# Routing for a mixture of experts: tile and row of each slot found separately, with small matrix multiplies in place of a sort over all tokens

### Which function is being tuned?

```python
h = x @ W.T + s[idx] * ((x @ A[idx].T) @ B[idx].T)
logits = h @ gate_w.T
_, sel = top_k(sigmoid(logits), 4)
w = take(softmax(logits), sel); w = w / w.sum()
cw_large[t, sel] += w ;  cw_small[t, sel // 2] += w
large = sum_e cw_large[:, e] * (silu(h @ Wg[e]) * (h @ Wu[e])) @ Wd[e]
small = sum_c cw_small[:, c] * (silu(h @ cWg[c]) * (h @ cWu[c])) @ cWd[c]
out = x + large + 0.05 * small
```

### What was edited?

For each group, the key of a slot is split into its row (low 7 bits) and an (expert, parity) number, one of 64. VectorE marks the latter in a one-hot of 64 columns for each of the 4 choices (`mark`), and TensorE multiplies these marks with the row marks (`sum_marks`), giving for each group 64 x 512 sums, which ScalarE copies to SBUF as f16. TensorE also sums the choices into 17 prefix counts on 64 partitions. From these, VectorE computes on 64 partitions which tile each (expert, parity) of a block belongs to, makes two maps of 64 x 632, and 16 short multiplies of marks and maps give the table. The addition, comparison and sort over 128 x 512 keys and the 16 tile one-hots are gone. In the last group VectorE makes two of the three row marks that GpSimd made. The filler multiplies ahead of the last group's positions are 12 where 40 stood behind them. The table of SiLU is asked for earlier, the first tile no longer waits for the transpose of the second, and w_large_down is padded to 128 partitions. The new constants and index columns are made before the first group. The core of the diff:

```diff
-    LOWS_BEFORE = 4
-    POOL_HOTS = TOP_K - 1
-    RING = 4
+    LOWS_BEFORE, HIGHS_BEFORE, HIGHS_FIRST = 3, 5, 3
+    POOL_HOTS, VECTOR_HOTS = TOP_K - 1, 2
...
-    KEY_STEP, SLOT_STEP = 1 << 15, 1 << 14
+    KEY_STEP = 1 << 12
+    WAYS = KEY_STEP // P
+    PARTS = 2 * EXPERTS
+    HALF = BLOCKS // 2
...
-    KEEP, KEEP_BEFORE_ROWS, KEEP_BEFORE_TILES = 4, 40, 20
+    KEEP, KEEP_BEFORE_ROWS, KEEP_BEFORE_TILES = 4, 12, 20
...
-        w_large_down = sb("w_large_down", [INTER, EXPERTS, D])
+        w_large_down = sb("w_large_down", [P, EXPERTS, D])
...
-                for k in range(TOP_K - POOL_HOTS, TOP_K):
+                for k in range(TOP_K - POOL_HOTS, TOP_K if b < BLOCKS - UNROLL else TOP_K - VECTOR_HOTS):
...
+            def copy_marks(g):
+                act.wait_ge(marks_ready, g + 1)
+                nc.scalar.activation(row_marks(g), bank[g][0:PARTS, :].rearrange("p (u r) -> p u r", u=UNROLL),
+                                     ACT.Copy).then_inc(marks_copied, 1)
+            copy_marks(0)
+            copy_marks(1)
             make_row_hots(GROUPS - 1)
+            copy_marks(2)
+            nc.scalar.activation(silu_first[:, :], token_minus[:, 0:1], ACT.Silu)
+            act.wait_ge(small_up_loaded, 16)
+            act.wait_ge(ew_hots, GROUPS)
+            act.wait_ge(chosen_read, GROUPS)
+            act.wait_ge(spare_rows_stored, 16 * 2 * UNROLL)
+            def make_high(c):
+                nc.scalar.activation(w_high[:, c], w_small_up[:, c], ACT.Copy).then_inc(w_high_made, 1)
+            for c in range(HIGHS_FIRST):
+                make_high(c)
+            copy_marks(3)
             act.wait_ge(small_down_loaded, 16 * WEIGHT_PARTS)
             nc.scalar.activation(w_small_down[:, :, :], w_small_down[:, :, :], ACT.Copy, scale=SMALL_SCALE)\
                 .then_inc(small_down_scaled, 1)
-            act.wait_ge(small_up_loaded, 16)
-            act.wait_ge(counts_ready, 1)
-            act.wait_ge(spare_rows_stored, 16 * 2 * UNROLL)
-            def make_high(c):
-                nc.scalar.activation(w_high[:, c], w_small_up[:, c], ACT.Copy).then_inc(w_high_made, 1)
-            for c in range(SPLIT_FIRST):
+            for c in range(HIGHS_FIRST, HIGHS_BEFORE):
...
+                dve.tensor_copy(chosen_twice[:, :, :, :],
+                                chosen[:, :, :].unsqueeze(2).broadcast_to([P, EXPERTS, 2, UNROLL]))\
+                    .then_inc(chosen_doubled, 1)
...
-                dve.tensor_copy(key[:, blocks, :], group_key[:, :, :])
                 link(last)
                 link(dve.tensor_copy(key_int[:, 0, :, :], top_key[:, :, 0:TOP_K]))
-                link(dve.tensor_scalar(key_int[:, 1, :, :], key_int[:, 0, :, :], P - 1, None, ALU.bitwise_and))
+                dve.tensor_scalar(key_int[:, 1, :, :], key_int[:, 0, :, :], P - 1, None, ALU.bitwise_and)
+                link(dve.tensor_scalar(key_int[:, 2, :, :], key_int[:, 0, :, :], 7, -WAYS | 1,
+                                       ALU.arith_shift_right, ALU.bitwise_and))
                 dve.tensor_copy(slot_row[:, blocks, :], key_int[:, 1, :, :]).then_inc(rows_placed, 1)
+                dve.tensor_copy(slot_ew[:, :, :], key_int[:, 2, :, :]).then_inc(ew_step, 1)
...
+            def mark(g):
+                dve.wait_ge(ew_step, g + 1)
+                dve.tensor_tensor(ew_hot(g), iota_ew[:, :, :].unsqueeze(1).broadcast_to([P, UNROLL, PARTS, TOP_K]),
+                                  slot_ew[:, :, :].unsqueeze(2).broadcast_to([P, UNROLL, PARTS, TOP_K]),
+                                  ALU.is_equal).then_inc(ew_hots, 1)
...
                 place(g)
+                mark(g)
...
-            chain(dve.tensor_tensor(key[:, :, :], key[:, :, :], over_b(key_base[:, :]), ALU.add))
-            chain(dve.tensor_tensor(moved[:, :, :], key[:, :, :], over_b(limit[:, :]), ALU.is_ge))
-            chain(dve.tensor_tensor(moved[:, :, :], moved[:, :, :], over_b(shift[:, :]), ALU.mult))
-            chain(dve.tensor_tensor(key[:, :, :], key[:, :, :], moved[:, :, :], ALU.add))
-            for b in range(BLOCKS):
...
-            def make_tile_hot(b):
-                if b >= RING:
-                    dve.wait_ge(hots_used, b - RING + 1)
-                dve.tensor_tensor(tile_hot[:, b % RING, :, :],
-                                  iota_tile[:, 0:TILES, :],
-                                  slot_tile[:, b, :].unsqueeze(1).broadcast_to([P, TILES, TOP_K]), ALU.is_equal)\
-                    .then_inc(tile_hots, 1)
...
+            half_parts = slice(0, PARTS)
+            dve.wait_ge(chosen_read, GROUPS)
+            chain(dve.scalar_tensor_tensor(count_int[half_parts, :], prefix, part_sign[half_parts, 0:1],
+                                           offsets[half_parts, :], ALU.mult, ALU.add))
+            dve.tensor_scalar(way_int[half_parts, 0:BLOCKS], count_int[half_parts, 0:BLOCKS], 8, None,
+                              ALU.arith_shift_right)
+            chain(dve.tensor_scalar(way_int[half_parts, BLOCKS:], count_int[half_parts, BLOCKS:], 7, None,
+                                    ALU.arith_shift_right))
+            chain(dve.tensor_scalar(full[half_parts, :], way_int[half_parts, BLOCKS:], 0.0, None, ALU.max))
+            dve.scalar_tensor_tensor(rest_less[half_parts, :], full[half_parts, :], float(-P),
+                                     count_int[half_parts, BLOCKS:], ALU.mult, ALU.add).then_inc(rests_ready, 1)
+            dve.tensor_scalar(way[half_parts, :], way_int[half_parts, 0:BLOCKS], 2.0, first_way[half_parts, 0:1],
...
             weigh(GROUPS - 1)
-            for b in range(BLOCKS):
-                make_tile_hot(b)
...
+            make_row_hots(BLOCKS - 4)
+            dve.wait_ge(pairs_ready, 1)
+            dve.scalar_tensor_tensor(apart[half_parts, :], pairs, float(P - 2), part_odd[half_parts, :],
+                                     ALU.is_gt, ALU.mult).then_inc(apart_ready, 1)
+            dve.wait_ge(apart_ready, 1)
...
+            make_row_hots(BLOCKS - 3)
+            make_row_hots(BLOCKS - 2)
+            make_row_hots(BLOCKS - 1)
+            dve.wait_ge(starts_ready, 1)
+            chain(dve.tensor_copy(start_of[half_parts, :], starts))
+            chain(dve.tensor_tensor(gap[half_parts, :], gap[half_parts, :], start_of[half_parts, :], ALU.subtract))
+            chain(dve.tensor_scalar(moved[half_parts, :], way[half_parts, :], full_end[half_parts, 0:1],
+                                    gap[half_parts, 0:1], ALU.is_equal, ALU.mult))
+            chain(dve.scalar_tensor_tensor(tile_of[half_parts, :], way[half_parts, :], start_of[half_parts, 0:1],
+                                           moved[half_parts, :], ALU.add, ALU.add))
+            for n in range(2):
+                dve.tensor_tensor(tile_map(n), iota_tile[half_parts, 0:TILES, :],
+                                  tile_of[half_parts, n * HALF:(n + 1) * HALF].unsqueeze(1)
+                                  .broadcast_to([PARTS, TILES, HALF]), ALU.is_equal).then_inc(maps_made, 1)
...
+            dve.wait_ge(table_ready, 1)
+            chain(dve.scalar_tensor_tensor(empty[:, :], table, 0.0, empty_value[:, 0:TILES], ALU.is_equal, ALU.mult))
+            dve.scalar_tensor_tensor(gather_table[:, :], table, -1.0, empty[:, :], ALU.add, ALU.add)\
+                .then_inc(tables_written, 1)
+            dve.tensor_scalar(rest_columns[half_parts, :], rest_chosen[half_parts, :], rest_value[half_parts, 0:1], None,
...
+                pe.wait_ge(chosen_doubled, g + 1)
+                for b in range(g * UNROLL, (g + 1) * UNROLL):
+                    last = pe.matmul(prefix, chosen_twice[:, :, :, b % UNROLL].rearrange("p e w -> p (e w)"),
+                                     steps_up[:, BLOCKS - b:2 * BLOCKS + 1 - b], start=b == 0, stop=b == BLOCKS - 1,
+                                     skip_group_check=True)
+                last.then_inc(chosen_read, 1)
...
+            def sum_marks(g):
+                pe.wait_ge(ew_hots, g + 1)
+                for b in range(g * UNROLL, (g + 1) * UNROLL):
+                    pe.wait_ge(scalar_row_hots, b + 1)
+                    pe.wait_ge(pool_row_hots, b + 1)
+                    if b >= BLOCKS - UNROLL:
+                        pe.wait_ge(vector_row_hots, b - BLOCKS + UNROLL + 1)
+                    j = b % UNROLL
+                    for k in range(TOP_K):
+                        last = pe.matmul(bank[g][0:PARTS, j * P:(j + 1) * P], ew_hot(g)[:, j, :, k], row_hot[:, b, k, :],
+                                         start=k == 0, stop=k == TOP_K - 1)
+                last.then_inc(marks_ready, 1)
...
+            sum_marks(0)
+            sum_marks(1)
+            pe.wait_ge(rows_copied, BLOCKS)
+            keep_busy(KEEP_BEFORE_ROWS, 4)
             place(GROUPS - 1)
...
+            pe.wait_ge(rests_ready, 1)
+            pe.matmul(pairs, pair_of[0:PARTS, :], rest_less[0:PARTS, :], start=True, stop=True).then_inc(pairs_ready, 1)
```

(240 more changed lines are left out.)

52 lines of the change are left out of this document (15 added, 37 removed).

### Where does the old version spend its time?

One profiled execution on the slowest core, in us unless ns is written; L12 is line 12 of the kernel. 1 busy time (PEld: TensorE's weight loads), 2 busy tenths in 40 slices (PEclk: granted clock), 3 DMA queues, 4 the chain that ended last, 5 costly groups with the idle time before them and its releaser, 6 DMA issues.

```text
span 343.5 us, 6687 instructions
## 1 busy us (share of the span) xinstructions
PE 294.2 (86%) x1771; PEld 246.6 (72%) x1771; DVE 211.1 (61%) x695; ACT 141.2 (41%) x415; POOL 218.6 (64%) x299
## 2 busy tenths in 40 slices
PE   3999976797999999999999999999999999991000
PEld 1455543365888888999999999999999999980000
DVE  1257798985767775655555565655555565650894
ACT  0447657374443332344444444444444444440000
POOL 4005999947788887677777777777577777742000
PEclk9999996989999999999999999999999999998555
DMA  7999999523124334253333333333333333323998
GB/s 228 433 362 299 308 350 315 176 78 95 57 83 132 94 121 140 80 182 105 110 118 110 115 105 116 113 118 106 104 105 115 113 116 110 105 81 108 391 415 339
DMA packets 19123, 57.99 MB, mean 169 GB/s; under 512 B 4560, under 2 KB 7376, under 8 KB 18960
## 3 DMA queue, kind: packets, MB, share of 16 engines
q1 hardware_dynamic: 10784, 33.95, 28.4%
q0 software_dynamic: 7584, 23.31, 21.7%
q10 hardware_dynamic: 720, 0.30, 0.5%
HBM read 41.82 MB, written 15.73 MB: 168 GB/s over the span
## 4 chain that ended last, share of the span: by engine, by line
PE 76%; DVE 10%; DMA 8%; SPq 2%; issue 1%; ACT 1%; POOL 0%; POOLq 0%; DVEq 0%; ACTq 0%
PE bank L1104 16%; PE bank L1120 12%; PE bank L1155 8%; PE bank L1157 8%; PE bank L1113 5%; PE bank L1080 5%; DMA y_back<-y_rows 5%; PE bank L1151 4%; PE bank L979 3%; PE bank L1135 3%; PE bank L967 3%; PE bank L1137 3%; SPq L357 2%; PE bank L1152 2%; PE bank L999 2%; PE bank L987 1%
## 5 line engine op out<-in xcount | busy, mean ns | idle before, releaser
L420 POOL DMA_INDIRECT y_rows<-y_sb,scatter_index x79 | 81.0, 1026 | 36.8 <-issue 21.0
L413 POOL DMA_INDIRECT h_tile<-h_rows,gather_table x79 | 77.3, 979 | 29.6 <-issue 18.0
L565 ACT ACTIVATE tileT_high<-tileT 128x256 fp32r<-128x256 f32 x79 | 32.9, 416 | 93.8 <-DVE tileT L899 93.8
L1104 PE MATMUL bank<-w_high,tileT_high 128*128 (+1 forms) x158 | 70.6, 447 | 0.0
L1120 PE MATMUL bank<-w_large_up,tileT 128*128 x252 | 61.6, 326 | 0.0
L891 DVE TENSOR_TENSOR tileT_low<-tileT,tileT_high 128x256 fp32r<-128x256 f32 x79 | 33.6, 426 | 38.2 <-ACT tileT_high L565 38.2
L931 DVE COPY hiddenT<-bank 96x128 f32<-96x128 f32 (+1 forms) x79 | 24.8, 314 | 50.4 <-PE bank L1137 50.4
L408 POOL TENSOR_SCALAR row_hot<-iota_half,slot_row,token_value 128x128 f16<-128x128 f16 x48 | 39.5, 839 | 25.2 <-DVE slot_row L763 25.2
L1120 PEld LDWEIGHTS bank<-w_large_up,tileT 128*128 128x128 f32 x252 | 42.7, 190 | 3.5
L1104 PE MATMUL bank<-w_low,tileT_high 128*128 (+1 forms) x158 | 44.8, 284 | 0.0
L594 ACT ACTIVATE y_sb<-bank,h_tile 128x256 f32<-128x256 f32 x63 | 30.2, 479 | 25.6 <-PE bank L1157 25.6
(11 more groups left out here) (173 smaller groups left out, 512.7 us busy)
## 6 DMA issues: line engine op xcount, KB each, us to landing
y_back<-y_rows SPq DMA_DIRECT2D x16, 512.0 KB, 10.2
w_large_up<-large_up SPq DMA_DIRECT2D x8, 768.0 KB, 9.3
w_small_up<-small_up SPq DMA_DIRECT2D x1, 4096.0 KB, 14.6
w_large_down<-large_down SPq DMA_DIRECT2D x8, 384.0 KB, 11.0
h_rows<-h_sb SPq DMA_DIRECT2D x4, 640.0 KB, 5.1
xT<-x_blocks SPq DMA_DIRECT2D x4, 512.0 KB, 7.0
w_small_down<-small_down SPq DMA_DIRECT2D x8, 256.0 KB, 10.8
x_back<-x_rows SPq DMA_DIRECT2D x4, 512.0 KB, 3.9
```

Source lines behind the costliest of these rows:

```text
L413: pool.indirect_dma_start(h_tile[:, t % H_RING, :], None, h_dram[:, :], bass.IndirectOffsetOnAxis(gather_table[:, t:t + 1].bitcast(U32), 0))\
L420: pool.indirect_dma_start(y_dram[:, :], bass.IndirectOffsetOnAxis(scatter_index[:, j:j + 1].bitcast(U32), 0), y_sb[:, j, :], None).then_in ...
L565: nc.scalar.activation(tileT_high[:, t % 2, :, :], tileT[:, t % 2, :, :], ACT.Copy)\
L1104: last = pe.matmul(out, rows[:, j, part, :], rhs(w, part), start=t < MIXED and c == 0 and n == 0, stop=c == KC - 1 and n == len(small) - 1 ...
```

### How fast was the old version?

| what | before |
|---|---|
| median of three runs | 344.91 us |
| the profiled execution: time, span | 345.43 us, 343.5 us |
| TensorE (PE) busy, share of span | 294.2 us, 86% |
| VectorE (DVE) | 211.1 us, 61% |
| ScalarE (ACT) | 141.2 us, 41% |
| GpSimd (POOL) | 218.6 us, 64% |
| granted TensorE clock, mean | 0.943 |
| load of w_large_down | 8 transfers of 384 KB, median 11.0 us to landing |
| chain that ended last, by engine | PE 76%, DVE 10%, DMA 8% |

### Faster or slower?

About level: a run takes 0.26% more time than it did.

The changed kernel takes 345.99 us (median of 18 runs), the one before 344.93 us (18 runs of its own). The ratio is 1.0026, 95% interval 1.0015 to 1.0037: slower by 1.06 us. The profiled execution of the changed kernel took 345.88 us with a span of 344.0 us.

What follows compares the result with a forecast made beforehand. TensorE bounds the tile stage, VectorE's chain the middle stage. A table 4.6 us earlier and 1.28 us of SiLU load, 6 us on paper, less 2.5 and 1 us, gave some 2.6 us faster: 342.3 us, between 338.6 and 345.8 us.

Steps and rivals of the forecast that it cites:

- The new late chain: Middle stage, behind the last group's positions: an estimated 9.5 us of small steps, row marks and two maps.
- The added work per group: Before the last positions: one-hot about 0.9 us, with copies about 1.4 us a group; 2.8 us in all reaches them.
- The queue on TensorE: Last positions queue behind first group sums, last row copies and twelve fillers: 2.5 us of waiting on VectorE.
- The fillers before the tiles: Twenty fillers ahead of the first tile last at least 4.49 us and outlast the first gather: 1 us more.
- strongest way to a slower kernel: Low-clock filler blocks: positions 5 us, first transpose 3 us late; padded load delays h store: about 346.5 us; slower overall 0.20.
- The SiLU table: First tile: the SiLU table load of 1.28 us leaves it, counted in the 6 us gain on paper.
- The sum: Whole kernel: table about 4.6 us earlier, 6 us gain on paper, part given back; net some 2.6 us faster.

### Why was the prediction wrong?

**Outcome and main cause.** The kernel came out 0.3% slower (345.99 against 344.93 us), where 342.3 us and a gain were forecast. The routing itself is faster: from the last group's rows to the finished table it takes 9.65 us where it took 16.76 us. Of these 7.1 us the added work per group took 3.2 us, about as forecast. The filler multiplies that the change put on the path took the rest and more: twelve ahead of the last group's positions, and twenty that now start after the table. With the twelve moved behind the positions and the twenty cut to eight, everything else as changed, the kernel takes 340.86 us, 5.13 us less than the changed one and 4.1 us less than the kernel before. Each edit alone gives 2.66 us (343.33 us) and 1.77 us (344.22 us).

**The new late chain: right.** About 9.5 us were forecast behind the last row positions, 9.65 us were measured. The sort over 128 x 512 keys and the tile one-hots were on the path, and their work left it.

**The added work per group: nearly right.** The forecast let 2.8 us of copies and wider one-hots reach the last positions. VectorE was free for them at 57.83 us instead of 54.67 us, 3.16 us later. A one-hot of 1,024 columns took 0.69 to 0.88 us, for an estimate of 0.9 us.

**The queue on TensorE: right in kind, too small.** Of the last positions waiting behind sums, row copies and fillers the forecast made 2.5 us; VectorE stood idle 3.69 us. The sums ended at about 58.0 us, so nearly all of the wait is the twelve fillers, 3.28 us, which ran at both clock levels. With the fillers behind the positions the wait was gone and the table was whole 3.07 us earlier; leaving them out altogether gave the same table (69.89 us) and nearly the same time (343.51 us).

**The fillers before the tiles: the step that failed most.** The twenty multiplies by zero that run ahead of the first tile were priced at 1 us beyond the first gather. They took the whole distance from the table to the first transpose: the first rows can be transposed at 76.5 us, as the kernel with eight fillers shows, and the twenty end at 79.3 us. Two things were missed. Before the change they started at 72.73 us, 0.88 us ahead of the finished table, and ran beside the gather; after it they stand behind a multiply that needs a result VectorE makes after the table, and start 0.33 us behind it. And they met the low clock: TensorE had waited from 61.8 to 65.2 us for VectorE's counts, the granted clock was 0.50 from about 66 to 76 us, and they took 5.87 instead of 4.49 us. Together the first transpose came 1.86 us later with a table that was 0.50 us earlier, so 2.36 us more lie between the two where 1 us was forecast. What each of the two costs alone was not run, nor how few fillers would do.

The forecast's strongest way to a slower kernel, 346.5 us, was both filler blocks at the low clock, with the positions 5 us and the first transpose 3 us late, and a late store of h. The fillers' half came true in the main: the last row positions came 6.61 us later, the first transpose 1.86 us; the first block ran at the low clock only in part (0.70, then 1.00). The late store did not come: the last one was issued at 66.4 us (67.3 us before).

The Trainium skill, in "TensorE: Matmul & The Clock Gate", section "Part 1: The HAM clock gate", says that "the default state is throttled, and activity releases the throttle". The rows here agree on both counts: 0.50 after the idle stretch, 1.00 again after the fillers had been running. What they add is that fillers on the path cost more than the release brings: with eight of them the clock is at 1.00 when the first up-projection starts, too.

**The SiLU table: a term that was mis-sized.** Its whole load of 1.28 us was counted as gain. Before, it was loaded from 80.17 to 81.45 us, while TensorE was still at the first up-projection, which ended at 81.25 us on its timeline; so only about 0.2 us of it stood on the path. From the first transpose to the first down-projection the changed kernel takes 6.73 us where it took 7.52 us. Most of these 0.79 us must come from the later transpose of the second tile, which the forecast gave no price: the first up-projection, which no longer waits for the second tile's rows, starts 0.90 us after the first transpose where it started 1.80 us after it. Neither change was run alone, so this split is read from the timelines.

**The sum.** 3.16 us (work before the positions) and 3.69 us (queue), less 0.24 us in the placing itself and 7.11 us (late chain), give -0.50 us at the table; 2.36 us more between table and first transpose and 0.79 us less behind it give 1.07 us at the first down-projection. The medians differ by 1.06 us, but so close an agreement is in part luck: these are two single executions, which differ by 0.45 us (345.88 against 345.43 us), since from the first to the last down-projection the changed kernel took 224.12 us against 224.57 us. In both, TensorE is busy for 225.34 of the 226 us from 84 to 310 us.

Against the forecast the largest misses are the fillers before the tiles (2.36 us for 1 us), the queue (3.69 for 2.5 us) and the gain in the first tile (0.79 for 1.28 us). The forecast also added up loosely: 2.8 and 9.5 us behind 56.85 us put the table at 69.15 us, 4.46 us earlier; with 1.28 us more, less 2.5 and 1 us, that is 2.2 us and not 2.6 us.

### What carries over to other kernels?

When work leaves a critical stretch, ask again what the idle-time work around it was hiding under: fillers that cost nothing beside a 17 us chain of VectorE work are on the path once it is gone, and a multiply that somebody waits for belongs ahead of them in the engine's order. Count a saved load or wait only by the part that ended last. The price of a filler depends on the clock at which it will run (0.22 us each for the twenty before the change, with the granted clock at 0.93 to 1.00; 0.44 us each for the eight of the 340.86 us kernel, nearly all at 0.50), so look at what its engine does in the microseconds before it.

### What did the runs show of the hardware?

Keeping TensorE busy did not by itself keep its clock: with the twelve fillers behind the last positions, from 58.3 to 61.1 us, and sums at clock 1.00 after them, the clock was again at 0.50 from 67.5 us. In the four windows of 2 us from 60 to 68 us TensorE had been busy for 1.09, 1.58, 1.53 and 1.08 us.

The load of w_large_down grew from 384 KB to 512 KB a transfer when it was padded from 96 to 128 partitions, and landed sooner: a median of 8.5 us against 11.0 us. The queue that moved most of the bytes, these loads among them, moved more in a smaller share of its engines' time (queue, kind: packets, MB, share of 16 engines), first before, then after:

```profile
q1 hardware_dynamic: 10784, 33.95, 28.4%
```

```profile
q1 hardware_dynamic: 11040, 35.00, 27.1%
```

The padding was not run alone, and loads that were not padded landed sooner too: w_small_down (256 KB) in 8.4 instead of 10.8 us, w_large_up (768 KB) in 7.8 instead of 9.3 us. So that the padding is the cause is not shown. The Trainium skill, in "DMA: Bandwidth & Descriptors", section "Rules for kernel authors", advises 128 partitions and at least 1 MiB a transfer for the most bandwidth; no run here tests it.

The sixteen multiplies that make the table took 2.43 us, 152 ns each for 79 columns, on the path and at clock 0.50. The low clock is not the reason: in the kernel with eight fillers before the tiles the same sixteen took 2.44 us with the granted clock at 1.00 in every half microsecond from 69.5 to 72.5 us. What sets their length was not tried.
